# Row statistics, transposes and exponentials regrouped in the first two stages of an eight-core two-layer model

### Which function is being tuned?

```python
# x: (16, 2048, 1024)
xn = layernorm(x)
q, k, v = (split(xn @ W.T + b) for W, b in ...)        # 16 heads of 64
scores = (q @ k^T + q_stp @ cross(k3, v3)^T) * temp      # second term: inner size 3
s = (softmax(scores) @ v) @ Wo.T + bo
g = silu(mixture_of_16_experts(xn))                      # top 4 by router logits of xn
x = x + s * g
# layer 2 (RWKV-like mixing and a dense FFN) follows; the change leaves it alone
```

### What does the change do?

Stage one: the four squares are issued on ScalarE one behind the other, each summing its row into a statistics column with `accum_out`, and VectorE's four sums over the squares go. The transposes use three PSUM regions for two and no longer wait for VectorE's counter. For the tiles that aren't the core's own (14 of 16 in a batch entry) ScalarE writes PSUM straight into the bf16 assembly buffer, where before it copied to an f32 tile that VectorE cast; the own tiles keep both steps. The stores wait for ScalarE too.

Stage two: the loop over 16 key chunks becomes one over 8 pairs. Both chunks' scores are written to one PSUM bank, one exponential takes 512 columns, and the value products of a pair follow the scores of the next pair.

```diff
--- before.py
+++ after.py
@@ -328,19 +328,15 @@
                 w_x = dma(P, "sync", xt_b[i], x_in[b, ti * 128:(ti + 1) * 128, :])
             P.wait("vector", "sync", w_x)
             P.wait("scalar", "sync", w_x)
+            sqw = 0
+            for i in range(4):
+                sqw = P.emit("scalar", lambda s, i=i: s.activation(
+                    out=xsq, in_=xt_b[i], func=AF.Square,
+                    accum_out=stat[:, 4 + i:5 + i]), inc=1)
+            prev_sq = P.cnt["scalar"]
             for i in range(4):
                 P.emit("vector", lambda v, i=i: v.reduce_sum(
                     out=stat[:, i:i + 1], in_=xt_b[i], axis=AX.X))
-            vsq = []
-            for i in range(4):
-                if i >= 1:
-                    P.wait("scalar", "vector", vsq[i - 1])
-                sqw = P.emit("scalar", lambda s, i=i: s.activation(
-                    out=xsq, in_=xt_b[i], func=AF.Square), inc=1)
-                P.wait("vector", "scalar", sqw)
-                vsq.append(P.emit("vector", lambda v, i=i: v.reduce_sum(
-                    out=stat[:, 4 + i:5 + i], in_=xsq, axis=AX.X), inc=1))
-            prev_sq = P.cnt["scalar"]
             vm = 0
             for i in range(4):
                 vm = P.emit("vector", lambda v, i=i: v.tensor_scalar(
@@ -377,28 +373,34 @@
             for i, ti in enumerate(tis):
                 P.wait("tensor", "vector", vxn)
                 P.wait("tensor", "scalar", P.cnt["scalar"])
-                P.wait("tensor", "vector", P.cnt["vector"])
                 is_loc = ti < NTL
                 if is_loc:
                     P.wait("scalar", "tensor", prev_lg)
                 evs = []
                 for dc in range(8):
-                    reg = pbig[:, (dc % 2) * 512:(dc % 2) * 512 + 128]
-                    if dc >= 2:
-                        P.wait("tensor", "scalar", evs[dc - 2])
-                        P.wait("tensor", "vector", P.cnt["vector"])
+                    reg = pbig[:, (dc % 3) * 512:(dc % 3) * 512 + 128]
+                    if dc >= 3:
+                        P.wait("tensor", "scalar", evs[dc - 3])
                     tw = transp(P, reg, xn_b[i][:, dc * 128:(dc + 1) * 128], idf)
                     P.wait("scalar", "tensor", tw)
-                    sf = P.emit("scalar", lambda s, dc=dc, reg=reg: s.copy(
-                        out=xnf[:, dc * 128:(dc + 1) * 128], in_=reg), inc=1)
+                    if is_loc:
+                        sf = P.emit("scalar", lambda s, dc=dc, reg=reg: s.copy(
+                            out=xnf[:, dc * 128:(dc + 1) * 128], in_=reg), inc=1)
+                        P.wait("vector", "scalar", sf)
+                        P.emit("vector", lambda v, dc=dc, i=i: v.tensor_copy(
+                            out=asm_b[:, dc * 512 + i * 128:
+                                      dc * 512 + i * 128 + 128],
+                            in_=xnf[:, dc * 128:(dc + 1) * 128]))
+                    else:
+                        sf = P.emit("scalar", lambda s, dc=dc, i=i, reg=reg: s.copy(
+                            out=asm_b[:, dc * 512 + i * 128:
+                                      dc * 512 + i * 128 + 128],
+                            in_=reg), inc=1)
                     evs.append(sf)
-                    P.wait("vector", "scalar", sf)
-                    P.emit("vector", lambda v, dc=dc, i=i: v.tensor_copy(
-                        out=asm_b[:, dc * 512 + i * 128: dc * 512 + i * 128 + 128],
-                        in_=xnf[:, dc * 128:(dc + 1) * 128]))
                 if is_loc:
                     lreg = pbig[:, 1920:1920 + E]
                     P.wait("tensor", "scalar", evs[-1])
+                    P.wait("tensor", "vector", P.cnt["vector"])
                     for dc in range(8):
                         mm(P, lreg, xnf[:, dc * 128:(dc + 1) * 128],
                            rw_s[:, dc * E:(dc + 1) * E], dc == 0, False)
@@ -409,6 +411,7 @@
                         out=Sl(Lb, ti), in_=lreg), inc=1)
                 prev_xn_reads = P.cnt["tensor"]
             P.wait("sync", "vector", P.cnt["vector"])
+            P.wait("sync", "scalar", P.cnt["scalar"])
             for dc in range(8):
                 prev_asm = dma(P, "sync", xnbf[b, dc, :, g * 512:(g + 1) * 512],
                                asm_b[:, dc * 512:(dc + 1) * 512])
@@ -488,7 +491,7 @@
     xnb = A.b16(128, 8 * T)
     ofm = A.b16(128, 8 * JPC)
     vt = A.b16(128, 16 * 65)
-    pt = [A.b16(128, 256) for _ in range(2)]
+    pt = [A.b16(128, 512) for _ in range(2)]
     nmax = A.f32(128, 2)
     nmax8 = A.f32(128, 8)
     nm2 = A.f32(2, 128)
@@ -670,37 +673,48 @@
                 if hh == 0:
                     vcr_h[1] = emit_stp(1)
                 aexp, pvw = [], []
-                for kc in range(16):
-                    reg = PST[kc % 2][:, 0:256]
-                    if kc >= 2:
-                        P.wait("tensor", "scalar", aexp[kc - 2])
-                    elif kc == 0:
+                for p in range(8):
+                    bank = PST[p % 2]
+                    if p >= 2:
+                        P.wait("tensor", "scalar", aexp[p - 2])
+                    elif p == 0:
                         P.wait("tensor", "vector", vte[1])
                         P.wait("tensor", "gpsimd", gn)
                     else:
                         P.wait("tensor", "vector", vte[2])
-                    mm(P, reg, k_sb[0:65, ho + kc * 128: ho + (kc + 1) * 128],
-                       q_sb[0:65, hq: hq + 256], True, False)
-                    stw = mm(P, reg, pp_b[hh][:, kc * 128:(kc + 1) * 128],
-                             qstp_b[:, hq: hq + 256], False, True, inc=1)
+                    stw = 0
+                    for j in range(2):
+                        kc = 2 * p + j
+                        reg = bank[:, j * 256:j * 256 + 256]
+                        mm(P, reg, k_sb[0:65, ho + kc * 128: ho + (kc + 1) * 128],
+                           q_sb[0:65, hq: hq + 256], True, False)
+                        stw = mm(P, reg, pp_b[hh][:, kc * 128:(kc + 1) * 128],
+                                 qstp_b[:, hq: hq + 256], False, True, inc=1)
                     P.wait("scalar", "tensor", stw)
-                    if kc >= 2:
-                        P.wait("scalar", "tensor", pvw[kc - 2])
-                    aexp.append(P.emit("scalar", lambda s, reg=reg, kc=kc:
-                                       s.activation(out=pt[kc % 2], in_=reg,
+                    if p >= 2:
+                        P.wait("scalar", "tensor", pvw[2 * (p - 2) + 1])
+                    aexp.append(P.emit("scalar", lambda s, bank=bank, p=p:
+                                       s.activation(out=pt[p % 2],
+                                                    in_=bank[:, 0:512],
                                                     func=AF.Exp), inc=1))
-                    if kc >= 1:
-                        P.wait("tensor", "scalar", aexp[kc - 1])
-                        if kc == 1:
+                    if p >= 1:
+                        P.wait("tensor", "scalar", aexp[p - 1])
+                        if p == 1:
                             P.wait("tensor", "vector", vte[3])
-                        pvw.append(mm(P, ppv[0:65, 0:256],
-                                      vt[:, (kc - 1) * 65:kc * 65],
-                                      pt[(kc - 1) % 2], kc == 1, False, inc=1))
-                P.wait("tensor", "scalar", aexp[15])
-                pvw.append(mm(P, ppv[0:65, 0:256], vt[:, 15 * 65:16 * 65],
-                              pt[15 % 2], False, True, inc=1))
+                        for j in range(2):
+                            kc = 2 * (p - 1) + j
+                            pvw.append(mm(P, ppv[0:65, 0:256],
+                                          vt[:, kc * 65:(kc + 1) * 65],
+                                          pt[(p - 1) % 2][:, j * 256:j * 256 + 256],
+                                          kc == 0, False, inc=1))
+                P.wait("tensor", "scalar", aexp[7])
+                for j in range(2):
+                    kc = 14 + j
+                    pvw.append(mm(P, ppv[0:65, 0:256], vt[:, kc * 65:(kc + 1) * 65],
+                                  pt[7 % 2][:, j * 256:j * 256 + 256],
+                                  False, kc == 15, inc=1))
                 pv_last = pvw[-1]
-                s_pst = aexp[15]
+                s_pst = aexp[7]
                 P.wait("vector", "tensor", pv_last)
                 vrc = P.emit("vector", lambda v: v.reciprocal(
                     out=rc_row, in_=ppv[64:65, 0:256]), inc=1)
```

### What did one profiled run look like?

The page is one execution under the profiler, slowest core; times in us unless marked ns, Lnnn a source line. Parts: engine busy times, 40 slices in busy tenths (PEclk is TensorE's granted clock), DMA queues, the critical chain, the costliest instruction groups (busy, mean ns, idle before and its releaser), DMA issues.

```text
span 52624.5 us, 339716 instructions; the slowest of 8 cores (52192.7 to 52624.5 us)
## 1 busy us (share of the span) xinstructions
PE 26741.7 (51%) x88840; PEld 10071.6 (19%) x88840; DVE 13389.5 (25%) x22277; ACT 5513.2 (10%) x12209; POOL 1070.3 (2%) x2015
## 2 busy tenths in 40 slices
PE   1111166666666666666667666766652301333444
PEld 0000022222222222222222222222220100111222
DVE  2222233333333333331111111111122243211333
ACT  1111101110011101110000010110011000000111
POOL 0000000000000000000000000000000000000000
PEclk9999965555555555557767777767765655776555
DMA  0000100000000000002222222222221101222000
GB/s 31 31 31 31 35 9 5 5 5 9 5 5 5 7 6 5 5 5 41 38 43 33 39 44 38 36 43 37 38 43 48 49 29 39 61 56 50 15 15 16
DMA packets 774621, 1423.77 MB, mean 27 GB/s; under 512 B 106138, under 2 KB 369322, under 8 KB 770800
## 3 DMA queue, kind: packets, MB, share of 16 engines
q0 software_dynamic: 256384, 598.24, 7.1%
q1 hardware_dynamic: 516464, 803.81, 4.7%
HBM read 1696.98 MB, written 302.25 MB: 38 GB/s over the span
## 4 chain that ended last, share of the span: by engine, by line
PE 47%; DMA 21%; DVE 17%; issue 10%; ACT 4%; DVEq 1%; ACTq 0%; SPq 0%; POOLq 0%; PEldq 0%
PE pst L166 28%; PE pbig L166 11%; DMA arena<-w 8%; PE ppv L166 3%; DVE arena L562 3%; PE pbig L171 3%; DMA arena<-x 1%; DMA xnbf<-arena 1%; DMA arena<-xnbf 1%; DMA arena<-sqb 1%; ACT arena L392 1%; PE pst L171 1%; DVE arena L705 1%; DVE arena L396 1%; DMA arena<-yyf 1%
## 5 line engine op out<-in xcount | busy, mean ns | idle before, releaser
L166 PE MATMUL pst<-arena 128*128 128x512 bf16 (+5 forms) x60544 | 17288.5, 434 | 12198.3 <-DMA arena<-w 3181.2
L166 PEld LDWEIGHTS pst<-arena 128*128 128x128 bf16 (+3 forms) x60544 | 6737.4, 116 | 21998.4 <-issue 20512.1
L166 PE MATMUL pbig<-arena 128*128 128x512 bf16 (+7 forms) x15976 | 6131.6, 532 | 4450.8 <-DMA arena<-cdr 1071.3
L171 PE MATMUL pbig<-arena 128*128 128x128 f32 x3360 | 1472.7, 438 | 7365.1 <-DVE arena L372 3133.8
L166 PEld LDWEIGHTS pbig<-arena 128*128 128x128 bf16 (+6 forms) x15976 | 1743.6, 119 | 8619.7 <-issue 8068.4
L690 ACT ACTIVATE arena<-pst 128x256 bf16<-128x256 f32 x4096 | 1569.3, 383 | 14233.1 <-PE pst L166 14233.1
L839 DVE TENSOR_TENSOR arena<-arena 128x512 bf16<-128x512 bf16 x2048 | 1417.5, 692 | 6256.6 <-ACT arena L834 6256.6
L834 ACT ACTIVATE arena<-pst,arena 128x512 bf16<-128x512 f32 x2048 | 1407.0, 687 | 12834.2 <-PE pst L166 12834.2
L562 DVE TENSOR_SCALAR arena<-pbig,arena 64x512 bf16<-64x512 f32 x2048 | 1534.0, 749 | 3324.7 <-PE pbig L166 3126.3
L171 PEld LDWEIGHTS pbig<-arena 128*128 128x128 f32 x3360 | 603.2, 180 | 8308.2 <-issue 8308.2
L166 PE MATMUL ppv<-arena 128*65 128x256 bf16 (+1 forms) x4608 | 1742.3, 394 | 679.0 <-PE pst L166 79.4
(11 more groups left out here) (206 smaller groups left out, 9103.5 us busy)
## 6 DMA issues: line engine op xcount, KB each, us to landing
arena<-w POOLq DMA_DIRECT2D x520, 512.0 KB, 5.1
arena<-w POOLq DMA_DIRECT2D x1040, 256.0 KB, 3.6
arena<-x SPq DMA_DIRECT2D x288, 512.0 KB
xnbf<-arena SPq DMA_DIRECT2D x512, 128.0 KB
arena<-xnbf SPq DMA_DIRECT2D x128, 512.0 KB
arena<-yyf SPq DMA_DIRECT2D x112, 384.0 KB, 3.3
arena<-x1loc SPq DMA_DIRECT2D x64, 512.0 KB, 3.6
sqb<-arena SPq DMA_DIRECT2D x256, 128.0 KB
```

Of the source, the lines that this page charges most:

```text
L166: te.matmul(out, l, r, start=a, stop=b), inc=inc)
L171: te.transpose(out, i, d), inc=inc)
```

### How fast was the old version?

| | before |
|---|---|
| time, median of 3 runs | 52557.86 us (52476.55 to 52580.72) |
| profiled execution | 52626.02 us, span 52624.5 us |
| spans of the 8 cores | 52192.7 to 52624.5 us |
| busy of core 4: TensorE (PE) | 26741.7 us (51%) |
| busy: VectorE (DVE) / ScalarE (ACT) / GpSimd | 13389.5 us / 5513.2 us / 1070.3 us |
| stage one (x loads to the last bf16 casts) | about 0 to 6,500 us |
| stage two, heads: first and last reciprocal (line 705) | 6745.2 and 23691.1 us |

### What was expected?

Stage one was taken as a serial chain, the heads as paced by TensorE matmuls waiting for each other's completion; 565 + 1,490 + 50 = 2,105 us off 52,558 gives 50,450 us, expected between 50,200 and 50,800.

### Faster or slower?

Change in run time: -3.3%.

The kernel with the change takes 50781.25 us (median of 10 runs, 50600.04 to 50906.49) against 52564.13 us of the kernel before (median of 10, 52391.59 to 52702.51): ratio 0.9669, 95% interval 0.9649 to 0.9689. It is faster, by about 1,740 us by the ratio and 1,783 us by the medians; the ratio leaves out executions in which one die of the chip ran slower than the other. 50,450 us had been forecast.

A forecast was written before the change was run, and what follows sets the result against it.

The forecast's parts named there:

- Statistics: Stage one, first square to the means: sums run beside squares, 5.6 us for 14.4 us, saving 565 us in 64 groups.
- Transposes: Stage one: without the wait for the VectorE cast, a tile takes 5.4 us for 11.21, saving 1,490 us in 256 tiles.
- Heads: Key loop: pairs keep as many completion waits of TensorE, 2.16 us a pair; only the edges change, saving 50 us.
- Edges of the head: Ends of each head's key loop: the last product's 0.29 us wait shrinks, 0.2 us less in 256 heads, 50 us.
- The rival: Heads: every pair's value products wait for its exponential, 2,250 us in 2,048 pairs, ending at 52,750 us; slower given 0.02.

### Why was the prediction right in stage one and wrong in the heads?

The main cause of the gain is one removed wait in a serial stage, the first one, which loads, normalizes and transposes all rows. A transpose on TensorE used to wait for VectorE's counter, and so for the cast of the chunk just before it, though its PSUM region had long been copied out; with that one line deleted from the kernel before, and nothing else, stage one ended at 5,174 us instead of 6,501 us. The whole change ended it at 4,401 us. Since each group's loads stand behind the stores of the group before, what is saved on a group's chain comes off the end: with stage one alone changed the kernel took 50525.88 us for 52498.42 us. The second stage, the heads, lost 201 us of it; "heads" is the stretch from the first to the last reciprocal, in the mean of the cores.

- **Statistics.** It was said that squares and sums run side by side, 5.6 us for 14.4 us, which makes 565 us in 64 groups. Right: 5.32 us were measured, or 582 us.
- **Transposes.** It was said that a tile falls from 11.21 to 5.4 us at ScalarE's pace of 0.60 us a chunk, 1,490 us in 256 tiles. Right: 5.30 us and 0.60 us were measured. The reason given, that the cast holds the PSUM region, was a little off: ScalarE's copy frees the region, and the cast stood in the way through the wait for VectorE's counter alone. The two terms, with 5.91 us in 256 tiles, make 2,095 us against the 2,100 us by which stage one became shorter.
- **Heads.** It was said that the pairs keep as many waits of TensorE for its own completions as before, so that a pair takes 2.16 us, and that the head's edges save 0.2 us: 50 us less in all. This step failed. The heads took 201 us more; with the changed stage one and the old loop they took 16,952 us, against 17,157 us with the pairs and 16,956 us before. That waits for completions set the pace was right: with two of the four in each pair dropped, a pair took 1.75 us and the heads 16,231 us. (The key loops are some 4,620 us of the heads.) What was mis-sized is the pair, 2.27 us for 2.16 us. Counting the waits was not enough; what stands in the shadow of each had to be counted too. Before, the next chunk's first score matmul was issued while TensorE waited for a product to complete, and cost nothing. With the pairs, two chunks' scores follow each other, and the second chunk's two matmuls come 0.32 us apart each, because their weight loads of 0.10 us are not hidden there, 0.65 us for a step that took 0.54 us, while the wait between the two products has nothing to issue in it. One head's loop, from the first score to the last product, went from 17.39 us (15009.40 to 15026.79) to 18.03 us (12995.00 to 13013.03); 0.64 us in 256 heads is 164 us of the 201 (157 us in the mean over all heads and cores, 17.43 to 18.04 us).
- **Edges of the head.** The 0.29 us wait of the last product for its exponential was to shrink. It went (the last products follow each other at 0.54 us), but the first product came 2.78 us after the first score for 1.58 us before (15009.40 to 15010.98), because a pair must be scored before any exponential starts. The two cancel: without its six middle pairs the loop took 4.43 us before (17.39 - 6 x 2.16) and 4.41 us after (18.03 - 6 x 2.27). With the products moved between the scores the pair went back to 2.16 us, yet the heads stayed at 17,135 us, because then the wide exponential was waited for 0.46 us at a head's start and 0.51 us at its end.
- **The rest of the 201 us.** VectorE's waits for the projections, whose matmuls stand between the key loops and which the change leaves alone, grew by 20, 68 and 62 us on cores 0, 4 and 7, and their matmuls took a mean of 477 to 480 ns for 468 to 472, while the granted clock of the heads' stretch is 0.56 for 0.56 to 0.57. It goes with the pairs: in the two further kernels with pairs these matmuls took 474 to 490 ns on those cores, in the two with the old loop 463 to 469 ns. Why the clock differs there was not tried.
- **The rival** that each product waits for its pair's exponential, 2,250 us, did not come: in the middle of the loop ScalarE waits 1.73 us for TensorE.

The forecast gain was 2,105 us and 1,783 us came by the medians. 251 us of the 322 us that are missing are the heads (201 lost for 50 gained). The remaining 70 us are less than what the unedited part behind the heads varies from core to core, 28,588 to 28,938 us, and no run tells them apart from that.

### What carries over to other kernels?

Where an engine waits for another's counter, ask which of that engine's instructions the counter's value really stands for: here "everything VectorE has been given" held the next transpose behind a cast of data that had left PSUM already. When instructions are put together into larger units in a loop that waits for its own completions, write down what is issued in the shadow of each wait before and after; as many waits as before can still cost more. And a wider unit must be filled before its first consumer starts, so what it saves in the middle is compared with what it adds at both ends of every short loop.

### What did the runs show of the hardware that was not expected?

Whether a weight load hides behind the matmul before it depended on the pair. In the loop after the change, the load of 65 rows behind a product over 128 rows starts 0.10 us after that product's start, and the score follows the product after 0.19 us (13000.59 to 13000.78). Between the scores of 65 and of 6 rows each load starts 0.22 us after the load before it has ended, and so loads and matmuls follow each other at 0.10 + 0.22 = 0.32 us. The Trainium skill, "TensorE: Matmul & The Clock Gate", section "The mechanism", says in its list of what overlaps that loads overlap with running matmuls only when their row groups differ. The 0.32 us between the scores fit that; the load behind the 128-row product does not, since that product uses all rows. The same section names a background weight buffer as another way for a load to be pulled ahead; what decides between the two cases here no run shows.

Summing along the row inside ScalarE's square cost little: the read of the accumulator takes 0.19 us in the trace, and the squares follow each other at 1.24 us (1963.14 to 1964.38) with 1.06 us each, so four of them, 3 x 1.24 + 1.06 = 4.78 us, end inside the 5.18 us of VectorE's sums.
